# Cross-attention of an 8-core transformer block: one queries-by-keys score product, its softmax summed by ScalarE and its probabilities turned by TensorE

**Profile.** One profiled execution on the slowest core, in us unless ns is written; L12 is line 12 of the kernel. 1 busy time (PEld: TensorE's weight loads), 2 busy tenths in 40 slices (PEclk: granted clock), 3 DMA queues, 4 the chain that ended last, 5 costly groups with the idle time before them and its releaser, 6 DMA issues.

```text
span 271.6 us, 5433 instructions; the slowest of 8 cores (264.4 to 271.6 us)
## 1 busy us (share of the span) xinstructions
PE 235.5 (87%) x2144; PEld 210.0 (77%) x2144; DVE 157.4 (58%) x375; ACT 108.4 (40%) x238; POOL 61.7 (23%) x63
## 2 busy tenths in 40 slices
PE   0298999999998799999899799866979979899992
PEld 0267777488998698899789699744968968899992
DVE  2885440295655427622978647552447566978745
ACT  2313232263442223222265435535325238387730
POOL 0030000083000000000033433334234205574700
PEclk9999999999999889999999889996899999999999
DMA  6999999500699998018508979992990199000001
GB/s 175 251 299 379 315 304 353 201 0 2 95 123 131 111 130 105 8 45 115 98 2 120 122 94 139 299 163 42 293 315 11 41 294 358 10 0 2 0 0 60
DMA packets 11758, 38.08 MB, mean 140 GB/s; under 512 B 1590, under 2 KB 2614, under 8 KB 10046
## 3 DMA queue, kind: packets, MB, share of 16 engines
q1 hardware_dynamic: 11302, 37.64, 61.7%
q10 hardware_dynamic: 432, 0.11, 0.2%
HBM read 26.95 MB, written 0.41 MB: 101 GB/s over the span
## 4 chain that ended last, share of the span: by engine, by line
PE 64%; DMA 15%; DVE 12%; ACT 3%; issue 3%; SPq 1%; DVEq 0%; ACTq 0%
PE bank L286 10%; DMA k_stack<-k_lo 7%; DMA k_stack<-k_lo_late 6%; PE bank L762 5%; PE bank L862 4%; PE bank L293 4%; PE bank L581 3%; PE bank L779 3%; PE bank L583 3%; PE bank L582 3%; PE bank L595 3%; PE bank L737 3%; PE bank L555 2%; PE bank L695 2%; PE bank L596 2%
## 5 line engine op out<-in xcount | busy, mean ns | idle before, releaser
L1324 POOL TENSOR_TENSOR sums<-probs 128x300 f32<-128x300 f32 x32 | 26.6, 831 | 122.4 <-ACT probs L980 122.4
L1203 DVE TENSOR_REDUCE neg_top<-bank 100x1 f32<-100x724 f32 x32 | 28.7, 909 | 17.8 <-PE bank L737 17.6
L980 ACT ACTIVATE probs<-bank 128x300 f32<-128x300 f32 x64 | 23.6, 418 | 26.0 <-PE bank L762 24.1
L762 PEld LDWEIGHTS bank<-q_stack,k_stack 104*128 104x128 f32 x192 | 25.2, 192 | 4.1 <-issue 3.9
L762 PE MATMUL bank<-q_stack,k_stack 104*128 104x100 f32 x192 | 25.1, 269 | 3.2 <-ACT probs L980 3.2
L595 PE MATMUL bank<-c_hi,wk_hi 128*128 128x362 f32 (+1 forms) x64 | 23.0, 359 | 1.4 <-DVE k_lo L1120 1.3
L1305 POOL TENSOR_TENSOR mlp_lo<-mlp_raw,mlp_hi 128x512 fp32r<-128x512 f32 x16 | 21.6, 1371 | 10.4 <-ACT mlp_hi L884 10.4
L596 PE MATMUL bank<-c_lo,wk_hi 128*128 128x362 f32 (+1 forms) x64 | 21.0, 329 | 0.0
L597 PE MATMUL bank<-c_hi,wk_lo 128*128 128x362 f32 (+1 forms) x64 | 20.9, 327 | 0.0
L737 PE MATMUL bank<-k_stack,q_stack 96*100 96x362 f32 x64 | 16.6, 341 | 4.5 <-DMA k_stack<-k_lo_late 2.8
L884 ACT ACTIVATE mlp_hi<-mlp_raw 128x512 fp32r<-128x512 f32 x32 | 18.4, 618 | 5.0 <-DMA mlp_raw<-in_w_mlp_dram 5.0
(11 more groups left out here) (162 smaller groups left out, 520.6 us busy)
## 6 DMA issues: line engine op xcount, KB each, us to landing
mlp_raw<-in_w_mlp_dram SPq DMA_DIRECT2D x16, 512.0 KB, 10.9
mod_raw<-in_w_chunks_dram SPq DMA_DIRECT2D x6, 1024.0 KB, 15.0
k_stack<-k_hi SPq DMA_DIRECT2D x12, 361.0 KB, 9.1
c_raw<-in_ctx_dram SPq DMA_DIRECT2D x10, 256.0 KB, 5.7
k_stack<-k_lo SPq DMA_DIRECT2D x6, 361.0 KB, 12.1
k_stack<-k_hi_late SPq DMA_DIRECT2D x4, 361.0 KB, 10.6
wv_raw<-in_w_chunks_dram SPq DMA_DIRECT2D x2, 512.0 KB, 7.8
wq_raw<-in_w_chunks_dram SPq DMA_DIRECT2D x1, 1024.0 KB, 18.0
```

Of the source, the lines that this page charges most:

```text
L762: mm = pe.matmul(bank[0:n, TS_BANK + t // 3, (t % 3) * N:(t % 3 + 1) * N], k_stack[:, head, at_t:at_t + n], q_stack[:, head % HPF, head // ...
L1203: dve.tensor_reduce(neg_top[:, h:h + 1], bank[0:N, M_BANKS[h % 2]:M_BANKS[h % 2] + 2, 0:HALF], AX.XY, ALU.max, negate=True).then_inc(sm["n ...
L1324: pool.tensor_tensor(sums[:, h % SUM_BUFFERS], p[:, 0:3, :], p[:, 3:6, :], ALU.add).then_inc(sm["sum_done"], 1)
```

**Old kernel.**

| what | value |
|---|---|
| time, median of 3 runs (range) | 272.53 us (271.38 to 274.53) |
| profiled execution: its own time, span of its slowest core | 273.42 us, 271.6 us |
| busy share: PE, PE weight load, DVE, ACT, POOL | 87%, 77%, 58%, 40%, 23% |
| first score product of step M on the chain of waits | 128.79 us |
| group of three filler matmuls (362 columns each), start to the next head's M | 161.51 to 162.07 us |
| low part of a K piece, VectorE (line 1120), mean | 593 ns |
| reciprocal of the sums, VectorE 128x100 (line 1219), mean in 165 to 225 us | 782 ns |
| product with ones (line 785) for a group of four heads, on the chain | 0.49 to 0.64 us |
| PE busy in 150 to 160, 170 to 180, 180 to 190 us | 8.30, 9.07, 4.77 us |

**Computes.**

```python
# B=16, N=100 queries, S=722 keys, H=512, NH=16 heads of hd=32
q_c = _ln(x) @ W_qc + b_qc
kv_c = _ln(context) @ W_kvc + b_kvc
k_c, v_c = jnp.split(kv_c, 2, axis=-1)
...
c_attn_w = jax.nn.softmax(jnp.einsum('bhqd,bhsd->bhqs', q_c, k_c) * scale, axis=-1)
c_attn_out = jnp.einsum('bhqs,bhsd->bhqd', c_attn_w, v_c)
x = x + (c_attn_out.transpose(0, 2, 1, 3).reshape(B, N, H) @ W_cproj + b_cproj)
x_norm2 = modulate(_ln(x), shift_m, scale_m)
...                              # MLP, gated residual
```

**Modification.** Step TS, the maxima as rows, GpSimd's sums and the product with ones go. The scores of step M are the only ones: VectorE takes the maximum as before, ScalarE exponentiates them in place of TS (100x768, with the maximum as its bias) and its accumulator gives the sums; the query stack is scaled beforehand. The new step TP turns the probabilities (six transposes into one pair of banks); ScalarE copies the first half out, VectorE the second. The reciprocals are taken of 100x4 sums and broadcast by four small products. M runs 2 heads ahead instead of 7, and its banks come free after the exponential. The K stack is filled by 12 smaller DMAs instead of 3, the Q stack by 12 instead of 6; four groups of filler are placed before the first head and two more as well; the warm-up matmuls among the heads go; cproj0 and mod 4 trade places in the list.

```diff
-LEAD = 7
+LEAD = 2
-    s += keys(1, 0, 1) + keys(1, 1, 0) + values(1, 3)
-    filler = (keys(1, 1, 1) + [x for f in (2, 3) ...] + values(1, 4) + values(1, 5))
-    stacks = {HPF * f + HPF - 1: ("kstack", 1, f) for f in range(FC)}
+    s += keys(1, 0, 1) + keys(1, 1, 0) + values(1, 3) + keys(1, 1, 1)
+    filler = ([x for f in (2, 3) ...] + values(1, 4) + values(1, 5))
+    s += filler[:2]
+    del filler[:2]
+    stacks = {2: ("kstack", 1, 0), 6: ("kstack", 1, 1), 10: ("kstack", 1, 2), 15: ("kstack", 1, 3)}
...
         if h >= 0:
-            s.append(("TS", h))
+            s.append(("TP", h))
+            if h % HPF == HPF - 1:
+                s.append(("recip", h // HPF))
...
@@ sync: K stack
-                sp.wait_ge(sm["ts_mm"], 2 * HPF * (f + 1))
+                sp.wait_ge(sm["m_mm"], HPF * (f + 1))
...
-                sp.dma_start(k_stack[i * HD:(i + 1) * HD, HPF * f:HPF * f + HPF, :], part)
+                for r in range(HPF):
+                    sp.dma_start(k_stack[i * HD:(i + 1) * HD, HPF * f + r, :], part[r * HD:(r + 1) * HD, :])
@@ tensor
             elif kind == "M":
-                if h >= 2:
-                    pe.wait_ge(sm["neg_done"], h - 1)
+                if h >= 2:
+                    pe.wait_ge(sm["ctx_exp"], h - 1)
...
-            elif kind == "TS":
-                    if h >= 1 and t % 3 == 0:
-                        pe.wait_ge(sm["ctx_exp"], 2 * h - 1 + t // 3)
-                    mm = pe.matmul(bank[0:n, TS_BANK + t // 3, ...], k_stack[:, head, at_t:at_t + n], q_stack[...])
+            elif kind == "TP":
+                pe.wait_ge(sm["ctx_exp"], h + 1)
+                    if h >= 1 and t % 3 == 0:
+                        pe.wait_ge(sm[f"tp_copied{t // 3}"], h)
+                    mm = pe.transpose(bank[0:n, TP_BANK + t // 3, ...], weights[:, h % 2, t // 3, ...], ident[0:N, 0:N])
             elif kind == "PV":
+                for j in range(HPF):
+                    pe.matmul(bank[j * HD:(j + 1) * HD, PV_BANK, FC * N:(FC + 1) * N], recip_c[:, head:head + 1].to_broadcast([N, HD]), ident[0:N, 0:N], ...)
...
-                for part_sum in SUMS:
-                    for j in range(HPF):
-                        mm = pe.matmul(..., ones[:], sums[:, ..., part_sum, :], ...)
@@ scalar
-                act.activation(q_hi[:, f, :], bank[:, f, 0:T], ACT.Identity, bias=b("qc", f))
+                act.activation(q_raw[:, f, :], bank[:, f, 0:T], ACT.Identity, bias=b("qc", f))
+                act.activation(q_hi[:, f, :], q_raw[:, f, :], ACT.Copy, scale=SCALE)
...
-            elif kind == "TS":
-                for half in range(2):
-                    act.wait_ge(sm["ts_mm"], 2 * h + half + 1)
-                    act.activation(probs[...][:, 3 * half:3 * half + 3, :], bank[:, TS_BANK + half, 0:3 * N], ACT.Exp, scale=SCALE)
+            elif kind == "M":
+                act.wait_ge(sm["neg_done"], h + 1)
+                if h >= 2:
+                    act.wait_ge(sm["tp_mm"], 2 * (h - 1))
+                s_two = bank[0:N, M_BANKS[h % 2]:M_BANKS[h % 2] + 2, 0:HALF]
+                act.activation(weights[:, h % 2], s_two, ACT.Exp, bias=neg_top[:, h:h + 1], accum_out=total[:, h:h + 1])
+            elif kind == "TP":
+                act.wait_ge(sm["tp_mm"], 2 * h + 1)
+                act.activation(probs[...][:, 0:3, :], bank[:, TP_BANK, 0:3 * N], ACT.Copy)
@@ vector
+            elif kind == "TP":
+                dve.wait_ge(sm["tp_mm"], 2 * h + 2)
+                dve.tensor_copy(probs[...][:, 3:6, :], bank[:, TP_BANK + 1, 0:3 * N])
+            elif kind == "recip":
+                dve.reciprocal(recip_c[:, HPF * u:HPF * u + HPF], total[:, HPF * u:HPF * u + HPF])
             elif kind == "PV":
-                dve.reciprocal(recip_c[:], bank[:, PV_BANK, FC * N:(FC + 1) * N])
+                dve.tensor_copy(recip_rows[:], bank[:, PV_BANK, FC * N:(FC + 1) * N])
...
@@ gpsimd
-            elif kind == "TS":
-                pool.tensor_tensor(sums[:, h % SUM_BUFFERS], p[:, 0:3, :], p[:, 3:6, :], ALU.add)
```

More of the change, by code:

```diff
@@ L125, in plan @@
     load(0)
-    s += keys(1, 0, 1) + keys(1, 1, 0) + values(1, 3)
-    filler = (keys(1, 1, 1) + [x for f in (2, 3) for half in range(2) for x in keys(1, f, half)] + values(1, 4) + values(1, 5))
-    stacks = {HPF * f + HPF - 1: ("kstack", 1, f) for f in range(FC)}
[L130 to L135, removed]
+    s += keys(1, 0, 1) + keys(1, 1, 0) + values(1, 3) + keys(1, 1, 1)
+    filler = ([x for f in (2, 3) for half in range(2) for x in keys(1, f, half)] + values(1, 4) + values(1, 5))
+    s += filler[:2]
+    del filler[:2]
+    stacks = {2: ("kstack", 1, 0), 6: ("kstack", 1, 1), 10: ("kstack", 1, 2), 15: ("kstack", 1, 3)}
+    loads = {15: [1, "cproj", 2, "mod4"], 22: [3, 4, 5, 6, "mod5"]}
+    highs = {2: (0, 0), 4: (0, 1), 19: (1, 0), 20: (1, 1), 22: (2, 0), 23: (2, 1)}
+    later = {21: [("mod", 4)], 22: [("modturn", 4), ("cproj0", 0)], 23: [("cproj0", 1)], 24: [("cproj0", 2)],
+             25: [("cproj0", 3), ("x2add", 0)], 26: [("x2turn", 0), ("x2_st", 0)], 27: [("x2_rs", 0, 0), ("x2_rs", 0, 1)],
+             28: [("x2_rs", 0, 2), ("x2_norm", 0)], 30: [("x2back", 0), ("cproj1", 0)], 31: [("cproj1", 1)]}
     blocks = {HPF * (u + 1) + 1: u for u in range(UNITS - 1)}
@@ L211 @@
 PIECE_BANKS = {"start": (0, 1, 6, 7), "self": (6, 7), "turn": (4, 6, 7), "norm": (5, 6, 7, 2, 3, 6),
-               "gap": (6, 7), "cross": (7,), "late": (0, 1), "tail": (7, 6)}
+               "gap": (6, 7), "cross": (7,), "tail": (7, 6)}
 def phase(x):
     if x[0] in ("mod", "modturn"):
-        return "start" if x[1] < 2 else "self" if x[1] < 4 else "late" if x[1] == 4 else "tail"
+        return "start" if x[1] < 2 else "self" if x[1] < 4 else "cross" if x[1] == 4 else "tail"
     if x[0] == "K":
@@ L371, in emit @@
     mem.update(region("cross_place", CT * D + 480, [("c_raw1", [P, CT, D], F32)],
[L372 to L376, removed]
+                      [("ca_raw", [P, 2, N], F32), ("ca", [P, FC, T], F32), ("neg_top", [N, HEADS], F32),
+                       ("total", [N, HEADS], F32), ("recip_c", [N, HEADS], F32), ("recip_rows", [P, N], F32), ("weights", [N, 2, 2, HALF], F32)]))
+    neg_top, total, recip_c = mem["neg_top"], mem["total"], mem["recip_c"]
+    ca_raw, ca, recip_rows, weights = (mem[n] for n in ("ca_raw", "ca", "recip_rows", "weights"))
     c_raw, v_ctx = [mem["c_raw0"], mem["c_raw1"]], [mem["v0"], mem["v1"]]
@@ L380, in emit @@
     prob, prob_t = [mem["prob0"], mem["prob1"]], [mem["prob_t0"], mem["prob_t1"]]
-    q_stack, q_hi, q_lo = mem["q_stack"], mem["q_hi"], mem["q_lo"]
+    q_stack, q_hi, q_lo, q_raw = (mem[n] for n in ("q_stack", "q_hi", "q_lo", "q_raw"))
     probs = [mem[f"probs{i}"] for i in range(2 * HPF)]
@@ L399, in w @@
         return mem[f"w{name}_{part}"] if isinstance(name, str) else mem[f"mlp{name}_{part}"]
-    ident_landed, cond_landed, bias_landed, rows_landed = (sem(n) for n in ("ident_landed", "cond_landed", "bias_landed", "rows_landed"))
+    ident_landed, cond_landed, bias_landed = (sem(n) for n in ("ident_landed", "cond_landed", "bias_landed"))
     landed = {n: sem(f"landed_{n}") for n in ["x", "xt"] + CHUNKS + list(range(MC))}
@@ L406, in emit @@
     k_landed = [[sem(f"k_landed{b}_{f}") for f in range(FC)] for b in range(B)]
-    q_landed = [sem(f"q_landed{g}") for g in range(2)]
+    q_landed = [sem(f"q_landed{f}") for f in range(FC)]
     out_stored = sem("out_stored")
-    names = ("silu_done w_hi w_lo w_lo_pool zeroed mod_mm mod_copied mod_turned mod_added gated_x pool_set mask_done rows_set cleared "
+    names = ("silu_done w_hi w_lo w_lo_pool zeroed mod_mm mod_copied mod_turned mod_added gated_x pool_set cleared "
              "st_x mv_x rstd_x_done x_normed st_c mv_c rstd_c_done ctx_normed x_turned xm_ready0 xm_ready1 "
@@ L494, in stack_k @@
             else:
-                sp.wait_ge(sm["ts_mm"], 2 * HPF * (f + 1))
+                sp.wait_ge(sm["m_mm"], HPF * (f + 1))
             hi, lo = k_parts(bt, f)
-            for i, part, done in ((0, hi, "k_hi_done"), (2, hi, "k_hi_done"), (1, lo, "k_lo_done")):
+            pieces = [(0, hi, "k_hi_done"), (2, hi, "k_hi_done"), (1, lo, "k_lo_done")]
+            for i, part, done in pieces:
                 sp.wait_ge(sm[done], NTH[("K", bt, f, 1)])
-                sp.dma_start(k_stack[i * HD:(i + 1) * HD, HPF * f:HPF * f + HPF, :].bitcast(F32), part.bitcast(F32)
-                             ).then_inc(k_landed[bt][f], 16)
+                for r in range(HPF):
+                    sp.dma_start(k_stack[i * HD:(i + 1) * HD, HPF * f + r, :].bitcast(F32),
+                                 part[r * HD:(r + 1) * HD, :].bitcast(F32)).then_inc(k_landed[bt][f], 16)
         for step in PLAN:
@@ L508, in _ @@
                 stack_k(step[1], step[2])
[L509 to L513, removed]
             elif step[0] == "qstack":
-                for g, (first, last) in enumerate(((0, 1), (1, FC))):
+                for f in range(FC):
```

(91 more changed lines are left out.)

103 lines of the change are left out of this document (30 added, 73 removed).

**After the run.** New time over old: 1.037, so slower.

The kernel after took 282.04 us (median of 4 runs, 281.36 to 284.20) against 271.95 us before beside it: a ratio of 1.037, 95% interval 1.028 to 1.046. It is slower by about 10 us. The metric is the slowest core; the mean span of all eight cores is given too where it tells something else.

A forecast was written before the change was run, and what follows sets the result against it. The prediction took a loop through three engines to bound the heads: 83 us plus 4 us, started 3.4 us later, ends 2.6 us later; less 0.4 us for the reciprocal, about +2 us: 274.5 us, range 265 to 285 us.

The forecast's parts named there:

- A loop through three engines: Among the heads: copy, transposes, next scores, maximum, exponential and semaphores wait in a ring; 3.6 us for two heads.
- 2.6 us a head, 83 us for 32 heads: Pace of the heads: 1.8 us from the loop, 2.25 us with TensorE's work between, plus about 0.35 us side work.
- Exponential 0.86 us: ScalarE's exponential in the loop, sized from 0.42 us at 300 and 0.62 us at 512 columns.
- Maximum 0.96 us: VectorE's maximum in the loop, now over 768 columns, sized from 0.91 us for 724 columns.
- six transposes cost what six products did: TensorE's transposes of a head in the loop were to take 0.57 us, like the six TS matmuls before.
- 4 us for filling and for the last head: Added to the 83 us of the 32 heads for the stage's filling and its last head: 4 us.
- The DMA waits go, which alone is worth about 10 us: Among the heads: K stacks start about twelve heads before use, so TensorE's waits for late K stack DMAs go.
- Six filler groups moved ahead start the stage 3.4 us later: Ahead of the heads: the moved filler delays the stage's start, 128.8 us before, by 3.4 us.
- The cheaper reciprocal gives back 0.4 us: The cheaper reciprocal saves 0.4 us against a stage end forecast 2.6 us later than before.

**Why the prediction was right on the side and the range, and where it fell short.**

The measured outcome, 10 us slower, is the sum of two opposite effects. The main cause of the loss is that the new softmax ties TensorE, VectorE and ScalarE into loops, where the kernel before had its score products run seven heads ahead. Without the maximum in those loops the kernel after took 271.0 us in place of 282.0 us; the exponentials came every 2.48 us on average instead of 2.83 us, and all 32 heads took 84.5 us in place of 96.7 us. With a third buffer for the exponentials alone, the maximum kept, it took 277.0 us. Against that stands a gain that has nothing to do with the softmax: the 12 small DMAs for each K quarter, put alone into the kernel before, brought it to 265.2 us. Compared with that kernel, the rest of the change costs 282.04 - 265.18 = 16.9 us. The profiled runs of the two lie 15.2 us apart, and there the cost divides into 11.1 us longer among the heads (96.7 against 85.6 us), a 4.6 us later start of the heads (128.35 against 123.77 us), and 0.4 us given back behind them.

Point by point:

- "A loop through three engines" (copy, transposes, scores, maximum, exponential, for two heads): right. The copy behind an exponential, the transposes behind the copy, scores, maximum and exponential behind them are what the engines wait for in the trace. TensorE, 87% busy before, spends less time busy among the heads than before (75.7 us of 97 against 77.9 us of 89) and still ends later.
- "2.6 us a head, 83 us for 32 heads": this step was mis-sized; it measured 2.83 us from exponential to exponential. The loop of two heads that it counted, 5.2 us for a pair with its side work, was not too short: behind an exponential that began at 160.42 us, the maximum two heads on was ready at 165.03 us, 4.6 us later. It missed a second loop, of one head: an exponential overwrites the buffer that the transposes two heads back read, those wait for ScalarE's copy, and the copy stands behind the previous exponential. That is 2.25 us from one exponential to the next at full clock, so a pair of a long and a short interval took 3.29 + 2.25 us. With three buffers the short interval fell to 1.46 us and the time by 5.0 us; with the transposes ordered ahead of the next scores it fell by 5.1 us; with both by 4.6 us (in the mean over the cores by 5.7, 9.0 and 8.6 us).
- "Exponential 0.86 us": measured 0.90 us. The read of the accumulator, which the sum left out, changed little: exponential, read and copy together took 1.30 us (163.71 to 165.01 us), where the sum had 1.28 us. The Trainium skill, page "ScalarE: Activation LUTs", section "Rules for kernel authors", budgets 0.3 us and 0.83 ns an element for an ACTIVATE; as an estimate that is 0.94 us for 768 columns, and the trace's 0.90 us agrees to 0.04 us.
- "Maximum 0.96 us" and "six transposes cost what six products did": the maximum took 0.955 us; the transposes took 0.71 to 0.72 us on the chain at full clock, not 0.57 us, and 1.23 us at half clock.
- "4 us for filling and for the last head": mis-sized, it measured 8.9 us. First scores to first exponential took 1.4 us, and last exponential to the end of the last PV 7.5 us.
- "The DMA waits go, which alone is worth about 10 us": the waits went, but the size and the place were off. The small DMAs alone are worth 7.0 us, of which 5.0 us lie ahead of the heads, where the forecast had none, and only 2.2 us among them: it looked only at the K stacks of the second batch element. The kernel after shows the same 5.0 us ahead of the heads. That is why its heads began at 128.35 us and not 3.4 us late as forecast.
- "Six filler groups moved ahead start the stage 3.4 us later": 4.6 us against the kernel before with small DMAs, with the other changes ahead of the heads in it.
- "The cheaper reciprocal gives back 0.4 us": right. From the last PV to the end it is 54.6 us in place of 55.0 us.
- The clock was not in the forecast. Most of the stretch from 128 to 150 us ran at the lower level, but with the clock held up by idle matmuls the kernel took 283.2 us. It is worth about 2 us in the first eight heads. It goes with the waiting: without the maximum the granted clock was 1.00 there with no idle matmuls.
- The forecast of 274.5 us lay 7.5 us below the measured time. That the miss is no larger is in part luck: the heads took 9.7 us longer than the 87 us forecast, and started 3.8 us earlier than the 132.2 us forecast.

Without the maximum the heads take 84.5 us, no longer than the 85.6 us of the kernel before with small DMAs; what is left between their profiled runs (268.2 and 264.4 us) is the start of the heads, 5.4 us later (129.18 against 123.77 us), less 1.1 us among them and 0.5 us behind them.

What stays open: whether the maximum hurts as a link of the loop or by filling VectorE's queue (it went away as a whole), and how much of its 11.0 us is the clock, which stayed up once it was gone.

**What to carry to other kernels.**

Count the loops, not only the work: for each buffer that an engine overwrites, follow who must have read it and what stands in front of that reader in its own queue; each such path that closes, divided by the number of heads by which it moves on, is a floor for the pace. Here the exponential of one head, the copy, the transposes and the exponential of the next head moved on by one head with two buffers; a third buffer lets the same path move on by two. Leaving out a second product saved little here, as TensorE was fed by work seven heads ahead, and giving up that distance cost more. Where a change bundles a structure with a data movement, try the movement alone: here it was a gain of 7.0 us hidden in a loss of 10. And where the metric is the slowest core, look at all cores before two edits are called equal.

**What the runs showed of the hardware.**

- Copying K within on-chip memory in 12 DMAs of 90.2 KB, each from 32 partitions to 32, beats 3 of 361 KB from 128 partitions to 32. One lands in a median of 2.2 us against 9 to 12 us, and the queue's share fell from 61.7% to 49.3% of the engines' time for the same bytes. Each issue took 0.59 us on its queue. In the kernel after none of them is on the chain of waits; in the kernel before with the small DMAs they are 4.9% of the span there, and without the maximum 12 of them stand ahead of a DMA of weights for which TensorE then waits 3.1 us. The Trainium skill, page "DMA: Bandwidth & Descriptors", section "Rules for kernel authors", advises coalescing many small transfers into one large one, and for bandwidth 128 partitions a DMA; for this copy the measurement decides the other way. The size of a DMA and the interleaving of its partitions changed together, so which of them did it was not told apart.
- ScalarE's exponential over 100x768 took 0.90 us with a bias for each row and 0.81 us without one; the accumulator read behind it took 0.19 us, and the next operation starts 0.10 us after it starts (164.50 and 164.60 us).
